# First layer of the edge filters as one product of stacked high and low parts, and node rows normalised one iteration ahead

**Trace summary.** The page is one execution under the profiler, slowest core; times in us unless marked ns, Lnnn a source line. Parts: engine busy times, 40 slices in busy tenths (PEclk is TensorE's granted clock), DMA queues, the critical chain, the costliest instruction groups (busy, mean ns, idle before and its releaser), DMA issues. The chain is left out here.

```text
span 6362.3 us, 104068 instructions
## 1 busy us (share of the span) xinstructions
PE 5048.5 (79%) x25004; PEld 3452.3 (54%) x25014; DVE 3640.2 (57%) x6664; ACT 2640.6 (42%) x6588; POOL 3308.4 (52%) x3737
## 2 busy tenths in 40 slices
PE   0999988887999999999996676767777776519980
PEld 0555555556888888888885343422222224416650
DVE  8883333336888888888884655544444444522224
ACT  0778665555666666666663223200000000102220
POOL 1777555556677777777773011047777773140006
PEclk9999998998999999999998788889999997559995
DMA  6556655556777777777777231247777775053337
GB/s 263 214 211 240 223 199 199 206 194 222 253 255 254 251 254 253 254 253 252 255 250 239 91 130 73 87 139 208 208 208 208 208 208 120 31 191 115 115 113 226
DMA packets 402642, 1252.62 MB, mean 197 GB/s; under 512 B 64477, under 2 KB 78001, under 8 KB 401713
## 3 DMA queue, kind: packets, MB, share of 16 engines
q0 software_dynamic: 219200, 721.66, 34.8%
q1 hardware_dynamic: 120048, 296.28, 12.8%
q10 hardware_dynamic: 63360, 234.32, 11.4%
HBM read 844.25 MB, written 407.76 MB: 197 GB/s over the span
## 5 line engine op out<-in xcount | busy, mean ns | idle before, releaser
L748 POOL DMA_INDIRECT p_got<-table_a,p_words x880 | 908.4, 1032 | 575.4 <-DMA p_words<-rows 255.2
L327 POOL DMA_INDIRECT rows<-p_stage,p_index x784 | 795.2, 1014 | 638.0 <-ACT p_stage L454 425.4
L1381 PE MATMUL p_ps_a<-p_got,p_hot 128*128 128x512 f32 x1760 | 826.8, 614 | 317.9 <-DMA p_got<-table_b,p_index 217.3
L1353 POOL DMA_INDIRECT p_got<-table_b,p_index x880 | 841.3, 956 | 311.7 <-issue 231.3
L776 PEld LDWEIGHTS p_ps_a<-p_hot,p_m 128*128 128x128 f32 x5280 | 728.5, 191 | 233.2 <-issue 0.6
L351 PE MATMUL p_ps_w<-p_wf,p_h 128*128 128x512 f32 x1568 | 832.6, 612 | 0.0
L811 ACT ACTIVATE p_hot<-p_hot,p_words 128x128 f32<-128x128 f32 x2640 | 820.3, 389 | 14.4
L1381 PEld LDWEIGHTS p_ps_a<-p_got,p_hot 128*128 128x128 f32 x1760 | 322.0, 193 | 818.2 <-issue 749.5
L861 DVE SCALAR_TENSOR_TENSOR p_sums<-p_sums,edge_keep,p_ps_a 128x1024 f32 x441 | 564.4, 1280 | 350.6 <-PE p_ps_a L779 350.6
L779 PE MATMUL p_ps_a<-p_hot,p_m 128*128 128x128 f32 x5280 | 733.9, 275 | 0.0
L776 PE MATMUL p_ps_a<-p_hot,p_m 128*128 128x128 f32 x5280 | 731.8, 275 | 0.0
(11 more groups left out here) (293 smaller groups left out, 7500.1 us busy)
## 6 DMA issues: line engine op xcount, KB each, us to landing
p_words<-rows ACTq DMA_DIRECT2D x440, 520.0 KB, 3.7
rows<-p_zeros SPq DMA_DIRECT2D x98, 520.0 KB, 2.6
packed<-p_zeros SPq DMA_DIRECT2D x53, 512.0 KB, 7.6
p5b_rows<-packed SPq DMA_DIRECT2D x106, 256.0 KB, 2.6
results<-p5b_y SPq DMA_DIRECT2D x106, 256.0 KB, 2.0
agg<-p_sums SPq DMA_DIRECT2D x49, 512.0 KB, 4.3
p_agg<-agg SPq DMA_DIRECT2D x49, 512.0 KB, 5.3
p_got<-table_a,p_words POOLq DMA_INDIRECT x880, 4.2
```

Of the source, the lines that this page charges most:

```text
L327: nc.gpsimd.indirect_dma_start(out=io["rows"], out_offset=bass.IndirectOffsetOnAxis(ap=index[:, k, c:c + 1], axis=0), in_=stage[:, k, c, : ...
L748: nc.gpsimd.indirect_dma_start(out=got[:, u, c, :], out_offset=None, in_=io["table_a"], in_offset=bass.IndirectOffsetOnAxis(ap=words[:, u, ...
L1353: nc.gpsimd.indirect_dma_start(out=got[:, k, c, :], out_offset=None, in_=io["table_b"], in_offset=bass.IndirectOffsetOnAxis(ap=index[:, k, ...
L1381: nc.tensor.matmul(ps_a[:, g, :], hot[:, u % 2, c, :], got[:, u, c, :], start=(c % 2 == 0), stop=(c % 2 == 1)).then_inc(spent, 1)
```

**Timings so far.**

| what | us |
|---|---|
| median of three runs (6358.64 to 6363.01) | 6358.81 |
| the profiled execution's own time | 6364.17 |
| its span | 6362.3 |
| TensorE busy in the span | 5048.5 |
| VectorE busy | 3640.2 |
| ScalarE busy | 2640.6 |
| GpSimd busy | 3308.4 |

**Computes.**

```python
x_n = layernorm(x)                                   # 6250 x 512
xs = x_n[:, :128] @ (W_in2f_s / sqrt(128))           # the node embedding
xv = einsum('nci,cf->nfi', x_n[:, 128:].reshape(n, 128, 3), W_in2f_v) / sqrt(128)
h = softplus(f_ij @ Wf1 + bf1) - log(2)              # first layer of the edge filters, 20 -> 128
W = (h @ Wf2 + bf2) * rcut_ij[:, None]               # second layer, by edge
# messages of an edge: sj, vj (the embedding of one end), u = r_ij / |r_ij|, and W, summed at the other end
```

**Modification.** The features of an edge are split on VectorE into a rounded part and its rest, each written twice, so that a column of features fills 128 partitions after the turn (in blocks of 32: rounded, rounded, rest, rest). The weights are stacked in the same way: GpSimd writes the rounded weights and their rests into one 128 x 128 tile. TensorE turns four blocks of 128 x 128 for a quad instead of one, and the first layer of a quad is one product of 512 columns in the type F32R instead of four of 128 in F32; the copy of the turned features is 512 columns wide instead of 128. Features are loaded when the split of their buffer is done, not when the turn is.

The measuring and normalising of node rows for pair j + 1 is put between the filter steps of pair j, and the loads of node rows move with it. The squared lengths of the edge vectors are computed on GpSimd instead of VectorE. The pieces of sorting hold 0, 4 and 8 filter steps per ten buckets instead of 0, 4 and 6, and the loop after them four per turn instead of two. Several tiles share memory in another way.

```diff
+        split = m.sb("split", [P, 2, 8, 2, 2, REC], F32R)
+        fT = m.sb("fT", [P, 512], F32R)
+        ident_r = m.sb("ident_r", [P, P], F32R)
...
-        wf1 = m.sb("wf1", [P, 4, P])
+        wf1 = m.sb("wf1", [P, P])
+        wf1_hi = m.sb("wf1_hi", [P, P], F32R)
+        wf1_r = m.sb("wf1_r", [P, P], F32R)
...
@@ sync: loads of features and node rows
...
+            def more_features(i, k):
+                sp.wait_ge(split_ok, 2 * i + 3 - k)
+                load_features(2 * i + 4 - k, k)
...
+            def with_rows(i, last):
+                more_features(i, 1)
+                clear_spare(i)
+                for k in range(1 if last else 2):
                     sp.wait_ge(xn_ok, 2 * i - 2 * EMB0 + k + 1)
                     load_x(2 * i - 2 * EMB0 + k + 2, k)
-                sp.wait_ge(turned, 4 * i + 4)
-                load_features(2 * i + 3, 1)
+                if not last:
+                    more_features(i, 0)
                 for k in range(2):
                     store_row(2 * i - 2 * EMB0 + k, k)
+
+            with sp.Fori(EMB0, NB - 2) as i:
+                with_rows(i, False)
+            with_rows(NB - 2, True)
...
@@ gpsimd: parts of the weights; squares of the edge vectors
...
+            link(nc.gpsimd.tensor_copy(wf1_hi[:], wf1[:]))
+            link(nc.gpsimd.tensor_copy(wf1_r[:], wf1[:]))
+            for at in (32, 96):
+                rows = slice(at, at + 32)
+                link(nc.gpsimd.tensor_tensor(wf1_r[rows, :], wf1[rows, :], wf1_hi[rows, :], ALU.subtract))
+            nc.gpsimd.tensor_copy(ident_r[:], ident).then_inc(wf1_ok, 1)
...
+            pool.wait_ge(rec_loaded, 16)
+            link(nc.gpsimd.tensor_tensor(length, rec[:, :, R_Y], rec[:, :, R_Y], ALU.mult))
+            for k in (1, 2):
+                link(nc.gpsimd.tensor_tensor(square, rec[:, :, R_Y + k], rec[:, :, R_Y + k], ALU.mult))
+                if k == 1:
+                    link(nc.gpsimd.tensor_tensor(length, length, square, ALU.add))
+            nc.gpsimd.tensor_tensor(length, length, square, ALU.add).then_inc(squares, 1)
...
@@ tensor
...
-            def turn(u, count):
-
-                pe.wait_ge(feat_in[u // 2], count)
-                nc.tensor.transpose(ps_f[:, 0:P], feat[:, u // 2, 4 * (u % 2):4 * (u % 2) + 4, :].rearrange("p j w -> p (j w)"),
-                                    ident).then_inc(turned, 1)
+            def turn(n, u):
+
+                pe.wait_ge(split_ok, n // 2 + 1 if isinstance(n, int) else 2 * n[0] + n[1] // 2 + 1)
+                for c in range(4):
+                    mm = nc.tensor.transpose(ps_f[:, c * P:(c + 1) * P].bitcast(F32R),
+                                             split[:, u // 2, 4 * (u % 2) + c].rearrange("p a b w -> p (a b w)"), ident_r[:])
+                mm.then_inc(turned, 1)
 
             def hidden(n, k):
                 pe.wait_ge(fT_ok, n + 1)
-                for c in range(4):
-                    mm = nc.tensor.matmul(ps_h[:, k, c * P:(c + 1) * P], wf1[:, c, :], fT[:], start=True, stop=True)
-                mm.then_inc(pre_h, 1)
+                nc.tensor.matmul(ps_h[:, k, :], wf1_r[:], fT[:], start=True, stop=True).then_inc(pre_h, 1)
...
@@ scalar
...
-                nc.scalar.copy(fT[:], ps_f[:, 0:P]).then_inc(fT_ok, 1)
+                nc.scalar.copy(fT[:], ps_f[:]).then_inc(fT_ok, 1)
...
@@ vector
...
+            def split_features(b, k, count):
+
+                dve.wait_ge(feat_in[k], count)
+                if not isinstance(b, int) or b >= 2:
+                    dve.wait_ge(turned, 2 * b - 2)
+                rows = feat[:, k].unsqueeze(2).to_broadcast([P, 8, 2, REC])
+                link(nc.vector.tensor_copy(split[:, k, :, 0], rows))
+                nc.vector.tensor_tensor(split[:, k, :, 1], rows, split[:, k, :, 0], ALU.subtract).then_inc(split_ok, 1)
+
+            link(nc.vector.tensor_scalar(work_i, src, 7, None, ALU.arith_shift_right))
+            link(nc.vector.tensor_copy(bucket[:], work_i))
+            link(nc.vector.tensor_copy(bucket_h[:], work_i))
+            split_features(0, 0, 16)
+            split_features(1, 1, 16)
...
-            def record_words():
-
-                dve.wait_ge(rec_loaded, 16)
-                link(nc.vector.tensor_scalar(work_i[:], src[:], P - 1, None, ALU.bitwise_and))
-                link(nc.vector.tensor_copy(rec[:, :, R_TGT], work_i[:]))
-                link(nc.vector.tensor_tensor(length, rec[:, :, R_Y], rec[:, :, R_Y], ALU.mult))
-                for k in (1, 2):
-                    link(nc.vector.tensor_tensor(square, rec[:, :, R_Y + k], rec[:, :, R_Y + k], ALU.mult))
-                    link(nc.vector.tensor_tensor(length, length, square, ALU.add))
-                nc.vector.tensor_copy(norm, length).then_inc(squares, 1)
+            def add_softplus(n, k):
+                dve.wait_ge(soft_ok, n + 1)
+                nc.vector.scalar_tensor_tensor(out=h[:, k, :], in0=ps_h[:, k, :], scalar=0.0, in1=soft[:, k, :],
+                                               op0=ALU.max, op1=ALU.add).then_inc(h_ok, 1)
+
+            add_softplus(0, 0)
+            dve.wait_ge(rec_loaded, 16)
+            link(nc.vector.tensor_scalar(work_i, src, P - 1, None, ALU.bitwise_and))
+            link(nc.vector.tensor_copy(rec[:, :, R_TGT], work_i))
+
+            def unit_vectors():
+
                 dve.wait_ge(lengths, 1)
                 link(nc.vector.reciprocal(norm, norm))
                 for k in range(3):
-                    link(nc.vector.scalar_tensor_tensor(out=rec[:, :, R_Y + k], in0=rec[:, :, R_Y + k], scalar=Y1_SCALE,
-                                                        in1=norm, op0=ALU.mult, op1=ALU.mult))
-
-            def filter_step(n, k, more=True):
-
-                dve.wait_ge(soft_ok, n + 2)
+                    last = nc.vector.scalar_tensor_tensor(out=rec[:, :, R_Y + k], in0=rec[:, :, R_Y + k], scalar=Y1_SCALE,
+                                                          in1=norm, op0=ALU.mult, op1=ALU.mult)
+                link(last)
+
+            def filter_step(n, u, i=None, more=True, more_split=True):
+
+                k = u % 2
+                if k == 0 and more_split:
+                    b = n // 2 + 2 if isinstance(n, int) else 2 * i + u // 2 + 2
+                    split_features(b, u // 2, 16 * i + 16 * (u // 4 + 2))
                 dve.wait_ge(w_ok, ONE + 4 * n)
-                nc.vector.scalar_tensor_tensor(out=h[:, 1 - k, :], in0=ps_h[:, 1 - k, :], scalar=0.0, in1=soft[:, 1 - k, :],
-                                               op0=ALU.max, op1=ALU.add).then_inc(h_ok, 1)
+                add_softplus(n + 1, 1 - k)
                 if more:
                     dve.wait_ge(turned, n + 4)
                     dve.wait_ge(pre_h, n + 3)
-                    nc.vector.tensor_copy(fT[:], ps_f[:, 0:P]).then_inc(fT_ok, 1)
+                    nc.vector.tensor_copy(fT[:], ps_f[:]).then_inc(fT_ok, 1)
...
-                per = (0, 4, 6)[w]
+                per = (0, 4, 8)[w]
+                links = per // 2
...
-                            filter_step(steps + per * b10 + step, step % 2)
+                            filter_step(steps + per * b10 + step, step % 4, steps // 4 + per // 4 * b10 + step // 4)
...
-                    if k % 4 == 3:
-                        filter_step(steps + 2 * b8 + k // 4, k // 4)
+                    if k % 2 == 1:
+                        filter_step(steps + 4 * b8 + k // 2, k // 2, steps // 4 + b8)
...
-            def embed_pair(j, tiles, n, last=False):
+            with dve.Fori(0, (4 * EMB0 - steps) // 4) as n4:
+                link.enter(n4, 2)
+                for u in range(4):
+                    filter_step(steps + 4 * n4 + u, u, steps // 4 + n4)
+                link.leave((4 * EMB0 - steps) // 4)
+
+            def measure_pair(j, tiles):
...
-                for k in tiles:
-                    dve.wait_ge(x_turned, ONE + 2 * j + k - 1)
-                    nc.vector.tensor_scalar(xn[:, k, :], xt[:, k, :], mv[:, k, 0:1], y[:, k:k + 1],
-                                            ALU.subtract, ALU.mult).then_inc(xn_ok, 1)
-                for u in range(4):
-                    k = u // 2
-                    if k in tiles and u % 2 == 0:
-                        dve.wait_ge(x_turned, ONE + 2 * j + k + 1)
-                        nc.vector.tensor_copy(xT[:], ps_x[:]).then_inc(xT_ok, 1)
-                    elif k in tiles:
-                        dve.wait_ge(embedded, ONE + 2 * j + k + 1)
-                        dve.wait_ge(row_out[k], ONE_DMA + 16 * j)
-                        nc.vector.tensor_copy(row[:, k, :], ps_x[:].rearrange("p k f -> p (k f)")).then_inc(row_ok, 1)
-                    if not last or u < 3:
-                        filter_step(n + u, u % 2, not last or u < 1)
-
-            with dve.Fori(0, NB // 2) as j:
-                link.enter(j, 14)
-                embed_pair(j, range(2), 4 * EMB0 + 4 * j)
-                link.leave(NB // 2)
```

(129 more changed lines are left out.)

**Predicted.** TensorE was taken to bound the embedding half, and GpSimd to be full while VectorE sorts. 6359 - 190 (embedding) + 35 (sorting) = 6204 us; predicted 6205 us, range 6160 to 6265.

**After the run.** The kernel now needs 2.7% less time.

The changed kernel takes 6186.12 us (median of four runs, 6185.31 to 6187.14) against 6359.99 us before (median of four, 6358.64 to 6363.01): 0.9726 of it, 95% interval 0.9709 to 0.9743, or 174 us less. The profiled execution took 6187.14 us with a span of 6185.3 us.

What follows compares the result with a forecast made beforehand.

Steps and rivals of the forecast that it cites:

- TensorE's wait and the fall of the clock go together: Embedding half: taking the 24.4 us per 200 us wait for normalised rows off TensorE should also end the clock's fall to 0.87.
- the first layer would save some 0.5 us a quad: TensorE, embedding half: one 512-column product replaces eight records, four transposes replace one; estimated 0.5 us less per quad at full clock.
- the embedding half would run near GpSimd's floor, at 1.43 us a scatter: Second half of the stage, 400 scatters: 1.43 us each, between GpSimd's 1.27 and the earlier 1.90.
- The gain forecast as 190 us: Embedding half: 400 scatters x 0.47 us saved each, 190 us.
- the sorting half (from the first scatter to the first turn of node rows) would lose 35 us: While VectorE sorts: 66 us of added VectorE work over some 60 quads, 35 us showing, GpSimd's floor hiding the rest.
- start-up would be about even: Before the scatters: start-up takes about the same time, no term in the sum.
- The way to the other side: Embedding half: statistics chain delays filter steps, scatters stay 1.90 us, all 66 us show: 6425 us; chance of slower 0.04.

**Why the prediction was right, and where a step missed.**

Main cause of the measured outcome: most of the 174 us went because TensorE, which sets the pace while node rows are embedded, no longer waits for VectorE to normalise them. Doing that part of the change alone took the kernel to 6219.1 us, beside 6367.8 us for the kernel before, and the half of the stage that embeds (from the first turn of node rows to the last scatter) from 753.5 to 605.3 us, so it is 148 of the 192 us that this half lost. It has two parts. Keeping the wait but filling it with spare products gave 64 us back, and the granted clock of the half was then 1.00, where it had been 0.90; this is what work at half speed behind each wait had cost. The other 84 us were the waits themselves. The remaining 44 us (605.3 to 561.5) come with TensorE's shorter first layer. That part alone, with the wait left in, took 55 us off the half and the kernel to 6322.7 us. So the two parts do not simply add: counted in the other order, the rows normalised ahead bring 137 us (698.5 to 561.5).

Point by point:

- *That TensorE's wait and the fall of the clock go together* was forecast and is shown. In the kernel before, the clock went from 1.00 through 0.90 to 0.50 behind an idle stretch of 3.48 us; with that stretch filled it stayed. The Trainium skill, page "TensorE: Matmul & The Clock Gate", section "HAM oscillation — how this bites in real kernels", tells the same of a loop that waits on transfers, whose next work starts at the low clock each time; the trace agrees, with 1.71 us for a first layer behind the wait and 0.89 us a quad later.
- *That the first layer would save some 0.5 us a quad (four columns of 128 edges, so four scatters) on TensorE* held. It can't be read from the durations, which overlap: four turns of 339 ns and a product of 798 ns look longer than what they replace. It is read from start to start. These are TensorE's rows of the changed kernel:

```profile
1090.76 0.38 PE L384 MATMUL p_ps_w<-p_bias,p_ones_h 65*128 65x512 bf16 x1
...
1091.43 0.80 PE L379 MATMUL p_ps_h<-p_fT,p_wf_r 128*128 128x512 f32 x1
1092.08 0.39 PE L384 MATMUL p_ps_w<-p_bias,p_ones_h 65*128 65x512 bf16 x1
...
1092.76 0.86 PE L373 MATMUL p_ps_f<-p_ident_r,p_split 128*128 128x128 f32 x4
1093.46 0.39 PE L384 MATMUL p_ps_w<-p_bias,p_ones_h 65*128 65x512 bf16 x1
1093.69 1.02 PE L385 MATMUL p_ps_w<-p_wf,p_h 128*128 128x512 f32 x2
1094.55 0.38 PE L384 MATMUL p_ps_w<-p_bias,p_ones_h 65*128 65x512 bf16 x1
```

  A filter chunk (the second layer's bias and product for one column) alone takes 1.09 us (1093.46 to 1094.55). A chunk and the new first layer take 1.32 us (1090.76 to 1092.08), so the layer costs 0.23 us; a chunk and the four turns take 1.38 us, so the turns cost 0.29 us. With the rows normalised ahead and the old first layer, the distances are these; the rows of L365 and L359 are the products and the turns of node rows:

```profile
1002.63 0.38 PE L365 MATMUL p_ps_x<-p_w_s,p_xT 128*128 128x128 f32 x2
...
1003.52 0.38 PE L350 MATMUL p_ps_w<-p_bias,p_ones_h 65*128 65x512 bf16 x1
...
1004.60 1.05 PE L344 MATMUL p_ps_h<-p_fT,p_wf 128*128 128x128 f32 x8
1005.49 0.38 PE L350 MATMUL p_ps_w<-p_bias,p_ones_h 65*128 65x512 bf16 x1
...
1006.57 0.27 PE L338 MATMUL p_ps_f<-p_const,p_feat 128*128 128x128 f32 x1
1006.68 0.38 PE L350 MATMUL p_ps_w<-p_bias,p_ones_h 65*128 65x512 bf16 x1
...
1008.84 0.61 PE L359 MATMUL p_ps_x<-p_const,p_xn 128*128 128x128 f32 x4
1009.29 0.38 PE L350 MATMUL p_ps_w<-p_bias,p_ones_h 65*128 65x512 bf16 x1
```

  The old first layer takes 0.89 us (1004.60 to 1005.49) and the one turn 0.11 us. The saving is 1.00 - 0.52 = 0.48 us a quad, and the embedding halves of that kernel and the changed one differ by 43.8 us over 100 quads. The forecast set out from a busy time of 1.3 us a quad for the old first layer, part of it at the low clock, which is more than the 0.89 us that it costs at the full clock. It had no row that priced the new product or its turns, so that its 0.5 came out is partly luck.
- *That the embedding half would run near GpSimd's floor, at 1.43 us a scatter,* missed in its bound, though not much in its size. It runs at 561.5/400 = 1.40 us. GpSimd's floor of 1.27 us would be 5.07 us a quad; what sets the pace is TensorE, busy 100.00 of 100 us at a quad per 5.52 us, which is its own sum to within 0.03: four chunks of 1.09, 0.52 for the first layer and its turns, and 0.67 for the node rows (0.89 for the products and 0.45 for the turns of a node tile, which comes every two quads). GpSimd is close behind: its scatters have grown to 1025 ns in the mean, so with 0.30 us of issue it needs 1.33 us for each. The 1.43 was placed between two bounds and not built from these terms. The gain forecast as 190 us measured 192 us, and that it came so near is in part luck.
- *That the sorting half (from the first scatter to the first turn of node rows) would lose 35 us* was too much: it lost 15 us (534.0 to 549.1). The term was 20 us too large, and the whole forecast lay 19 us above the measured time. The operations cost about what was forecast: the wider copy of the features 689 ns where 0.69 us was expected, the two split operations 425 and 692 ns for two quads, 0.56 us a quad where 0.7 was expected. VectorE's busy time in the half grew by 81 us; what was forecast too high is the part of such work that shows. The half in both kernels, as busy us (and instructions) of TensorE's products, its weight loads, VectorE, ScalarE and GpSimd, then the granted clock, first in the kernel before:

```profile
163.80:697.80 534.00, 507.10 (x1986) 282.81 (x1984) 334.99 (x742) 425.31 (x808) 404.64 (x382) 1.00 0.60 226
```

  And in the changed kernel:

```profile
161.70:710.80 549.10, 489.26 (x1609) 229.52 (x1607) 416.07 (x834) 418.56 (x807) 400.05 (x379) 0.95 0.58 219
```

  GpSimd's busy time and issue fill nearly all of this half and did not grow (404.6 and 113.6 us before, 400.1 and 111.6 after). Its waits for staged columns did, from 15.8 to 37.4 us, and that is where the loss shows. In the same half TensorE's waits for the softplus sum grew from 17.0 us in 20 places to 47.3 us in 23, and its granted clock fell from 1.00 to 0.95, so that a part of the loss may again be work at the lower clock; no run tells this apart. With the stacked first layer and the rows normalised late the half was 547.9 us, with the rows normalised ahead and the old first layer 531.6 us. So the loss comes with the first layer and what was changed along with it (the splits, the wider copy, the spacing of the filter steps, the squares on GpSimd); which of these makes it was not tried.
- *That start-up would be about even* held: the first scatter came 2 us earlier.

The way to the other side, in which the chain of statistics would delay the filter steps where it now stands, did not happen. Between 1000 and 1100 us VectorE was busy 34.8 us before and 66.5 us after, and TensorE's products wait for another engine once in the embedding half, for 4.1 us.

**What to carry to other kernels.**

A short wait in front of an engine that sets the pace costs nearly twice if the clock falls behind it: here 84 us of waiting brought 64 us of half-speed work with it, so price a periodic wait on TensorE by the whole dip of the granted clock behind it. Work that another engine does for the next step belongs between the pacing engine's steps, one step ahead, as long as that engine has room. For what an instruction costs a full engine, read the distance from start to start with and without it, not the durations.

**What the runs showed of the hardware.**

- One product of 512 columns in F32R cost TensorE 0.23 us in the stream, where the F32 product of 512 columns of a filter chunk took 0.86 us (1093.69 to 1094.55), 3.7 times as long. The Trainium skill, page "FP8 and Floating Point Precision", section "TensorE Precision Notes", says that true FP32 takes four passes through the array; the measured ratio is near that.
- Spare work made the kernel slightly faster: four F32 products of 512 columns in each wait, thrown away, brought it to 0.9904 of the time before (0.9880 to 0.9928).
- Scatters on GpSimd were longer in the two kernels in which VectorE did the splits and the wider copy: between 1000 and 1200 us 1025 ns in the mean in the changed kernel and 1002 ns with its rows normalised late, against 959 ns with the rows normalised ahead and the old first layer, and 972 ns in the kernel before. What lengthens them was not tried. In the changed kernel GpSimd still waited 8.6 of these 200 us for staged columns, so TensorE and not GpSimd set the pace there.
